# Twelve Toeplitz groups per layer loaded as 64 rows and completed by ScalarE; the kernel sum transposed behind group 9

**Profiler page.** One profiled execution on the slowest core, in us unless ns is written; L12 is line 12 of the kernel. 1 busy time (PEld: TensorE's weight loads), 2 busy tenths in 40 slices (PEclk: granted clock), 3 DMA queues, 4 the chain that ended last, 5 costly groups with the idle time before them and its releaser, 6 DMA issues.

```text
span 1297.8 us, 25635 instructions
## 1 busy us (share of the span) xinstructions
PE 722.5 (56%) x8323; PEld 608.0 (47%) x8324; DVE 841.2 (65%) x1909; ACT 518.1 (40%) x1033; POOL 604.9 (47%) x786
## 2 busy tenths in 40 slices
PE   0006614789477938694769513551677888885000
PEld 0005514667476737673766412541566667664000
DVE  8997663649573867387746899761565667663383
ACT  1517770019501860078005832210343445442273
POOL 4171211417441654156423835877565540256584
PEclk9999956879697979797978855556898999998555
DMA  8500089992399429960992101111343442343132
GB/s 307 223 0 1 9 268 328 386 387 93 105 388 386 168 71 344 387 247 10 325 338 117 65 0 39 41 51 61 98 124 106 126 125 92 99 126 86 45 101 81
DMA packets 119536, 206.17 MB, mean 159 GB/s; under 512 B 18060, under 2 KB 41880, under 8 KB 118936
## 3 DMA queue, kind: packets, MB, share of 16 engines
q1 hardware_dynamic: 111256, 188.13, 40.7%
q0 software_dynamic: 8192, 16.79, 4.7%
HBM read 167.92 MB, written 36.96 MB: 158 GB/s over the span
## 4 chain that ended last, share of the span: by engine, by line
issue 33%; POOL 22%; PE 17%; DVE 15%; ACT 6%; another core or an unknown queue 4%; POOLq 1%; DMA 1%; SPq 0%; ACTq 0%; DVEq 0%
PE bank L979 8%; POOL zbuf L506 7%; PE bank L997 4%; POOL var L526 4%; POOL toep L577 3%; DVE stats L1035 1%; POOL mean_of L515 1%; PE bank L955 1%; ACT toep L670 1%; POOL rstd_of L482 1%; PE bank L924 1%; ACT hres L676 1%; POOL m L520 1%; POOL var L524 1%
## 5 line engine op out<-in xcount | busy, mean ns | idle before, releaser
L863 PE MATMUL bank<-zbuf,toep 128*128 128x128 f16 (+3 forms) x4096 | 195.4, 212 | 132.9 <-DVE zbuf L1179 80.0
L863 PEld LDWEIGHTS bank<-zbuf,toep 128*128 128x128 f16 x4096 | 189.4, 106 | 140.2 <-issue 74.1
L506 POOL TENSOR_TENSOR zbuf<-zbuf,w_cur 128x256 f32<-128x256 f32 x120 | 89.7, 747 | 212.7 <-DVE zbuf L1231 212.7
L979 PE MATMUL bank<-toep 128*128 128x256 f16 x1056 | 135.8, 280 | 62.5 <-issue 29.4
L563 POOL DMA_INDIRECT z_sorted<-toep x128 | 132.3, 1034 | 77.7 <-issue 30.7
L1231 DVE TENSOR_REDUCE zbuf<-bank 128x256 f32<-128x512 f32 x128 | 88.1, 688 | 117.8 <-PE bank L863 117.7
L979 PEld LDWEIGHTS bank<-toep 128*128 x1056 | 97.0, 100 | 90.8 <-issue 77.5
L896 PE MATMUL bank<-wo_cur,glu_work 128*128 128x256 f32 x512 | 134.7, 408 | 3.2 <-ACT glu_work L726 2.7
L726 ACT ACTIVATE glu_work<-bank,unscale_cur 128x512 f32<-128x512 f32 x64 | 42.5, 664 | 234.1 <-PE bank L883 234.1
L896 PEld LDWEIGHTS bank<-wo_cur,glu_work 128*128 128x128 f32 x512 | 96.3, 198 | 44.3 <-issue 17.0
L482 POOL TENSOR_TENSOR rstd_of<-var,neg_half 128x16 f32<-128x16 f32 (+1 forms) x20 | 53.0, 2649 | 124.6 <-DVE var L1048 124.4
(11 more groups left out here) (238 smaller groups left out, 1589.8 us busy)
## 6 DMA issues: line engine op xcount, KB each, us to landing
toep<-kernels_dram SPq DMA_DIRECT2D x128, 1024.0 KB, 14.0
toep<-z_sorted SPq DMA_DIRECT2D x88, 128.0 KB
y_sorted<-toep SPq DMA_DIRECT2D x88, 128.0 KB
z_sorted<-ln_tmp SPq DMA_DIRECT2D x2, 3072.0 KB, 24.8
z_sorted<-ln_tmp SPq DMA_DIRECT2D x1, 5120.0 KB, 27.1
hres<-in_x SPq DMA_DIRECT2D x1, 4096.0 KB, 12.4
toep<-in_x SPq DMA_DIRECT2D x1, 4096.0 KB, 13.2
out<-hres SPq DMA_DIRECT2D x8, 512.0 KB, 2.6
```

Of the source, the lines that this page charges most:

```text
L506: G.tensor_tensor(y, y, w, ALU.mult).then_inc(s_yw, 1)
L863: last = MM(dst[:, d * (B // 4):, :], toep16[:, g % SLOTS, c, d * P:(d + 1) * P, k], z_conv[:, 0:QUADS - d * (B // 4), g * GROUP + c].rear ...
L979: last = MM(out[:, piece % 2 * XP:(piece % 2 + 1) * XP], w1_row[:, pw, bass.ds(e + piece * P, P)], xT[:, k % 2, px * XP:(px + 1) * XP], st ...
```

**Old kernel.**

| | before |
|---|---|
| median of 3 runs | 1306.87 us (1301.48 to 1309.1) |
| profiled execution, its own time | 1299.51 us |
| span of the profiled execution | 1297.8 us |
| PE / PEld busy | 722.5 us (56%) / 608.0 us (47%) |
| DVE busy | 841.2 us (65%) |
| ACT busy | 518.1 us (40%) |
| POOL busy | 604.9 us (47%) |
| convolution matmuls, L863 | 195.4 us busy in 4 layers |
| idle of PE ahead of L863, released by a Toeplitz load | 30.4 us, 35 times |

**Task.**

```python
# per layer, h is (16, 128, 512)
z = layernorm_channels(h, ln_w[i], ln_b[i])
K = 2.0 * einsum('hn,hnl->hl', C, exp(dtA[:, :, None] * l)).real
y = irfft(rfft(z, n=2 * L) * rfft(K, n=2 * L), n=2 * L)[..., :L]   # causal convolution
y = gelu(y + z * D_skip[:, None])
out = einsum('oh,bhl->bol', W, y) + bvec[None, :, None]
h = out[:, :H] * sigmoid(out[:, H:]) + h
...
# after the four layers: residual, layernorm, and a router with 8 experts, two per token
```

**Change tried.** Twelve of the twenty groups from 12 on (13, 15, 16, 18, 20, 21, 23, 25, 26, 28, 30, 31) are loaded into rows 64 to 127 of their slot only. Row p is row p + 64 moved on by 64 columns, so ScalarE copies columns 0 to 447 of rows 64 to 127 (896 f16 per channel) into columns 64 to 511 of rows 0 to 63. TensorE waits for that copy before it uses the group. The twelve copies stand in ScalarE's order behind the copy into `y_bias`. Further, VectorE makes the kernel sum after group 5 instead of 1, TensorE transposes it behind group 9 instead of 1, and the bias additions begin after group 11 instead of 6.

Columns 0 to 63 of rows 0 to 63 are written by neither; they lie ahead of the kernel's first element in every group and keep the zeros of a whole load into the same slot.

```diff
+SUM_GROUP, TURN_GROUP, BIAS_LAG = 5, 9, 11
+HALF_P = P // 2
+HALF = [g for g in range(SLOTS, H // GROUP) if (g - SLOTS) % 5 in (1, 3, 4)]
...
+        toep_lines = toep16.rearrange("p s g l k -> p s g (l k)")
...
-                    src = bass.AP(kd, layer * (H * KROW * 2) + (g * GROUP * KROW + first) * 2,
-                                  [[2, P], [KROW * 2, GROUP], [1, 2 * L]])
-                    sp.dma_start(toep16[:, s].rearrange("p g l k -> p g (l k)"), src).then_inc(s_toep[s], 16)
+                    n = HALF_P if g in HALF else P
+                    src = bass.AP(kd, layer * (H * KROW * 2) + (g * GROUP * KROW + first + P - n) * 2,
+                                  [[2, n], [KROW * 2, GROUP], [1, 2 * L]])
+                    sp.dma_start(toep_lines[P - n:P, s], src).then_inc(s_toep[s], 16)
...
+                for g in HALF:
+                    s = g % SLOTS
+                    users = len(range(s, GROUPS, SLOTS))
+                    act.wait_ge(s_toep[s], (layer * users + g // SLOTS + 1) * 16)
+                    A(toep_lines[0:HALF_P, s, :, 2 * HALF_P:2 * L], toep_lines[HALF_P:P, s, :, 0:2 * (L - HALF_P)],
+                      ACT.Copy).then_inc(s_shift, 1)
...
                     pe.wait_ge(s_toep[g % SLOTS], (layer * users + g // SLOTS + 1) * 16)
+                    if g in HALF:
+                        pe.wait_ge(s_shift, layer * len(HALF) + HALF.index(g) + 1)
...
-                    if g == 1:
+                    if g == TURN_GROUP:
...
-                LAG, biased = 6, 0
+                LAG, biased = BIAS_LAG, 0
                 for g in range(GROUPS):
                     reduce(g)
-                    if g == 1:
+                    if g == SUM_GROUP:
                         kernel_sum()
```

More of the change, by code:

```diff
@@ L314, in build @@
         s_var, s_rstd = sem("ln_var"), sem("ln_rstd")
+        s_shift = sem("toep_rows_shifted")
         s_toep = [sem(f"toep_loaded{s}") for s in range(SLOTS)]
```

**Predicted.** The prediction took Toeplitz loads to bound the conv stage, then the copies; gains of 8 to 9 us a layer, 4 in the first, sum to about 30 us, less some for costlier halved loads: 1282 us, range 1268 to 1305.

**Outcome.** Slower: a run takes 5.9% more time than it did.

The changed kernel takes 1387.17 us (median of 10 runs, 1373.58 to 1414.63) against 1304.86 us before in the same comparison: a ratio of 1.0588, 95% interval 1.0547 to 1.0629. The ratio leaves out three slow executions of 1403 us and more; without them the median is 1381.54 us. So the kernel is 77 us slower, though it reads 25 MB less.

The account below looks back on a forecast made before the run.

Parts of the forecast that it names:

- if halved loads take half the time: Conv stage of a layer: twenty Toeplitz loads need 8 x 2.7 + 12 x 1.35 = 38 us instead of 54 us.
- The rival: Conv loads: 64 rows take as long as 128, the 54 us stay, some 2 us a layer gained, near 1300; chance 0.25.
- way to slower: Conv stage: halved loads keep 2.7 us, copies take 4 us or more, every layer 3 us longer, 1320 us; slower 0.09.
- The copies: Conv stage: 12 added ACT copies of 3,584 elements, about 3.2 us each, together 38 us.
- chain of copies: ACT's copies in order behind the bias copy become conv's limit: last ends near 396, group 31 near 398.
- The moved kernel sum: Conv stage: moving it takes away PE's 3.5 us stall behind group 1, which delays conv and the freeing of slots.

**Why the prediction was wrong.**

The prediction was 1282 us with a range of 1268 to 1305 and a chance of 0.78 for faster; the kernel takes 1387.17 us, at a ratio of 1.0588 to the kernel before, 5.9% slower.

**Main cause: loads into rows 64 to 127 alone do not take half the time, and whole loads between them come later.** The step that failed is "if halved loads take half the time", 1.35 us each beside whole ones of 2.7 us, which put the twenty loads of a layer at 38 us. With the halved loads and the moved kernel sum but without the copies (rows 0 to 63 of these groups then keep older values) the trace of the second layer shows two whole and three halved loads in 18.8 us, where the prediction's figures make 9.5: a halved load landed about 2.5 us behind the one before it, and a whole one behind halved ones 4.9 and 6.4 us. That kernel took 1360.57 us; with the moved kernel sum and bias additions alone, and whole loads, it took 1288.31 us. The halved loads cost 72 us.

**It is where the rows lie.** The same twelve loads with as many rows and bytes, but every second row from 0 to 126, again without copies, took 1236.09 us, 124 us less, and the queue ran at 379 GB/s instead of 218. The same bytes as all 128 rows of two channels took 1247.74 us, at 382 GB/s. So neither the size of the load nor the number of rows is at fault. With all twenty loads in the upper 64 rows the queue ran at a steady 204 GB/s, about half of the 386 of whole loads, with the DMA engines as busy. The Trainium skill (SBUF — State Buffer, Door 1: The DMA port swizzle) says that rows 64 to 127 reach eight of the sixteen ports; by its table, every second row reaches all of them. The two runs agree, with 204 and 379 GB/s. These kernels without copies leave older values in the rows or channels that they do not load, so they time the loads and are no replacements. The time behind the last convolution is 617 to 624 us in all the traces, so the older values do not change the stages behind it.

**The rival was named, and sized too small.** The prediction gave a chance of 0.25 to a halved load that takes as long as a whole one, and put the time near 1300 us; its way to slower, 1320 us, needed slow copies as well. Among their like halved loads do take nearly as long as whole ones: 524,288 bytes at 204 GB/s are 2.6 us, against 2.7. What was not foreseen is the mixture: two whole and three halved loads would then take 13.2 us and took 18.8 us in the stretch above. Both kinds share a queue whose engines stay busy in every slice; why the mixture costs more than the sum of its parts no run here shows.

**The copies: right in size, wrong in place.** One was estimated at 3.2 us and took 3.18. The prediction had the chain of copies as the limit of the stage; they came as an addition to the loads instead. They wait for the slow loads (118.4 us of ScalarE's idle time) and PE waits for them in turn (84.0 us). Beside halved loads they add 1.4% (ratios to the kernel before of 1.0588 with copies and 1.0453 without), beside whole ones 2.0% (1.0060 and 0.9863). With whole loads the trace shows where: the last two groups of a layer are both to be copied, one behind the other, behind the last loads, and the second layer's convolution takes 67.4 us instead of 62.5. Beside halved loads the place was not separated.

**The moved kernel sum: right.** The stall of PE behind group 1, 3.5 us in the trace before, is gone, and the second layer's convolution takes 62.5 us instead of 66.6 where nothing else is changed. Without halved loads and copies, the moved kernel sum and bias additions took 1288.31 us, a ratio of 0.9863 (0.9819 to 0.9907). Taken apart in this order, the parts are -1.4% for the moves, +5.9% for the halved loads and +1.4% for the copies; they add up to the +5.9% measured because each is the difference to the run before it.

**What to carry to other kernels.**

Before halving a load by leaving out rows, ask which rows remain: rows 64 to 127 alone ran the queue at 204 GB/s here and every second row at 379, against 386 for whole loads. When a wait names an engine that itself waits, follow it on; here PE named ScalarE's copies and these named the load. A copy that completes a buffer should not be put on the last groups of a stage, where nothing hides it: behind whole loads that cost about 5 us of a layer here.

**What was not expected of the hardware.**

Loads to rows 64 to 127 and loads to all rows slow each other down in one queue: 204 GB/s for the first kind alone, 386 for the second, and 218 in a mixture where 2 MiB of 3.5 are of the second kind; the two rates by themselves would give (3.67 MB in 2 x 2.7 + 3 x 2.6 = 13.2 us) 278. In the stretch of the mixture read above, the added time shows ahead of the whole loads, which landed 4.9 and 6.4 us behind the load before them instead of 2.7; the halved ones landed about 2.5 us behind. The busy share of the DMA engines stays at 9 tenths or more in all of these, so that share alone does not tell a queue at its rate from one at half of it; bytes per second do.
